# A graph layer's message: its high part as a second product out of PSUM, where it was a cast in SBUF

**Trace summary.** How to read it: one execution, slowest core, us unless ns; L and a number is a source line. 1 busy time by engine, 2 the same in 40 slices (tenths; PEclk the granted TensorE clock), 3 DMA queues, 4 the chain that set the end, 5 groups by cost and what they waited for, 6 DMA issues and landing times.

```text
span 3020.5 us, 45046 instructions
## 1 busy us (share of the span) xinstructions
PE 2189.1 (72%) x11486; PEld 1751.2 (58%) x11486; DVE 1706.8 (57%) x4601; ACT 1602.0 (53%) x2624; POOL 2246.3 (74%) x1619
## 2 busy tenths in 40 slices
PE   5976787777777777777777777877777777787345
PEld 4665565565556556556655655655665565566334
DVE  5655555556556555555655655555565565556387
ACT  4755565555555555555555655655555555555111
POOL 0287787877787887887877887778877778878744
PEclk9987888888888888888888888888888888888667
DMA  7866556555555555555555555565565565555465
GB/s 249 237 105 122 107 106 125 110 103 123 110 105 122 111 105 121 110 111 117 111 115 112 108 120 113 105 125 110 103 124 109 104 122 111 107 121 97 68 183 164
DMA packets 239018, 364.77 MB, mean 121 GB/s; under 512 B 63664, under 2 KB 165712, under 8 KB 238992
## 3 DMA queue, kind: packets, MB, share of 16 engines
q0 software_dynamic: 153504, 218.99, 42.4%
q1 hardware_dynamic: 80560, 125.26, 14.0%
q10 hardware_dynamic: 4928, 20.22, 1.8%
HBM read 234.68 MB, written 129.64 MB: 121 GB/s over the span
## 4 chain that ended last, share of the span: by engine, by line
issue 43%; POOL 30%; DMA 17%; DVE 3%; POOLq 1%; PE 0%; ACT 0%; ACTq 0%; DVEq 0%; SPq 0%
POOL work L454 17%; DMA agg<-work,target 17%; POOL agg L474 13%; DVE own L1012 1%; POOLq L299 1%; DVE st L823 0%; DVE yy L845 0%; DMA work<-agg 0%; DVE work L1003 0%; DVE yy L847 0%; POOLq L498 0%; POOLq L463 0%; POOLq L487 0%; PE z3a L692 0%; DVE newton L849 0%
## 5 line engine op out<-in xcount | busy, mean ns | idle before, releaser
L474 POOL DMA_INDIRECT agg<-work,target x784 | 1332.7, 1700 | 339.1 <-issue 249.2
L454 POOL DMA_INDIRECT work<-hn_tab,dst_c x784 | 842.7, 1075 | 301.9 <-issue 227.1
L759 PE MATMUL z3a<-a_p,f_p 128*128 128x512 f32 x1176 | 466.1, 547 | 314.0 <-DVE a_p L942 301.9
L600 ACT ACTIVATE stage<-z2a,b_sb 128x512 f32<-128x512 f32 x196 | 134.9, 688 | 961.6 <-DVE a_p L942 860.9
L929 DVE TENSOR_TENSOR target<-is_dup,src_c 128x8 int32<-128x8 f32 x98 | 16.4, 167 | 1061.3 <-DMA agg<-work,target 1061.3
L759 PEld LDWEIGHTS z3a<-a_p,f_p 128*128 128x128 f32 x1176 | 284.8, 254 | 493.3 <-issue 438.6
L942 DVE TENSOR_TENSOR a_p<-stage,a_p 128x512 fp32r<-128x512 f32 x784 | 504.9, 687 | 41.8 <-issue 19.9
L711 PE MATMUL z<-work,w_sb 128*128 128x512 f32 x196 | 155.7, 887 | 368.0 <-DVE work L911 368.0
L776 PE MATMUL wa<-f_p,a_p 128*128 128x256 f32 x2352 | 352.9, 296 | 0.0
L776 PE MATMUL wb<-f_p,a_p 128*128 128x256 f32 x2352 | 351.6, 295 | 0.0
L759 PE MATMUL z3b<-a_p,f_p 128*128 128x512 f32 x1176 | 349.9, 439 | 0.0
(11 more groups left out here) (138 smaller groups left out, 3465.1 us busy)
## 6 DMA issues: line engine op xcount, KB each, us to landing
src_r<-src_rows SPq DMA_DIRECT2D x98, 512.0 KB, 4.8
work<-dist SPq DMA_DIRECT2D x196, 128.0 KB
work<-env_d SPq DMA_DIRECT2D x196, 128.0 KB
work<-hn_tab,dst_c POOLq DMA_INDIRECT x784, 2.9
agg<-work,target POOLq DMA_INDIRECT x784
x_sb<-x SPq DMA_DIRECT2D x10, 640.0 KB, 7.0
agg<-own SPq DMA_DIRECT2D x10, 640.0 KB, 4.6
agg<-own POOLq DMA_DIRECT2D x10, 640.0 KB, 8.7
```

The lines of the kernel that those rows point to most:

```text
L454: pool.indirect_dma_start(out=hn_g[q][j // 2][:, (j % 2) * HID:(j % 2 + 1) * HID], out_offset=None, in_=hn_tab, in_offset=bass.IndirectOff ...
L474: pool.indirect_dma_start(out=agg[i], out_offset=bass.IndirectOffsetOnAxis(ap=target[q][:, j:j + 1], axis=0), in_=summed[q][j // 2][:, (j ...
L600: act.activation(a2[m], z2[m][:], ACT.Silu, bias=b23_sb[:, m:m + 1])
L759: i = nc.tensor.matmul(z3[m][:], f2_p[wi][:, kk, m * P:(m + 1) * P], a2_p[c1][ai][:, kk, :], start=kk + term == 0, stop=kk + term == 3)
```

**Timings so far.**

| what | value |
|---|---|
| median of 3 runs | 3019.06 us (3016.07 to 3021.1) |
| span of the profiled execution | 3020.5 us |
| PE busy | 2189.1 us, 72% |
| DVE (VectorE) busy | 1706.8 us, 57% |
| ACT (ScalarE) busy | 1602.0 us, 53% |
| POOL (GpSimd) busy | 2246.3 us, 74% |
| idle of DVE before `target` (line 929) | 1061.3 us, released by the DMA of scatters |
| chain that ended last | issue 43%, POOL 30%, DMA 17%, DVE 3% |

**Computes.**

```python
h   = relu(layernorm(x))
rbf = exp(-0.5 * ((d[:, None] - centers) / (abs(widths) + EPS_W)) ** 2) * env[:, None]
r   = silu(rbf @ rbf_w1 + rbf_b1) @ rbf_w2 + rbf_b2
W   = silu(silu(r @ filt_w1 + filt_b1) @ filt_w2 + filt_b2) @ filt_w3 + filt_b3
msg = (h[col] @ node_w + node_b) * W             # one row of 256 per edge
agg = segment_sum(msg, row, num_segments=6250)
g   = layernorm(h + agg) * ln_g + ln_b
return x + g * sigmoid(g @ gate_w + gate_b)
```

**Patch.** The high part is no longer cast from the message in SBUF: the product of PSUM and gathered rows is computed a second time, and written in fp32r. The semaphores of the two change places, so that `msg_ready` comes with the second product. The order becomes two products for each pair, then the two low parts.

```diff
-                    V.tensor_tensor(msg[pair][:], wps[pair][:], hn_g[q][s_half * 2 + pair], ALU.mult).then_inc(msg_ready, 1)
-
-
-                def high(pair):
-                    ve.wait_ge(msg_ready, c * 2 + pair + 1)
-                    V.tensor_copy(msg_p[s_half][pair][0][:], msg[pair][:]).then_inc(mhi_ready, 1)
+                    V.tensor_tensor(msg[pair][:], wps[pair][:], hn_g[q][s_half * 2 + pair], ALU.mult).then_inc(mhi_ready, 1)
+                    V.tensor_tensor(msg_p[s_half][pair][0][:], wps[pair][:], hn_g[q][s_half * 2 + pair], ALU.mult).then_inc(msg_ready, 1)
+
 
                 def low(pair):
                     hi, lo = msg_p[s_half][pair]
                     ve.wait_ge(mhi_ready, c * 2 + pair + 1)
+                    ve.wait_ge(msg_ready, c * 2 + pair + 1)
                     V.tensor_tensor(lo[:], msg[pair][:], hi[:].bitcast(F32), ALU.subtract).then_inc(mlo_ready, 1)
 
                 product(0)
-                high(0)
                 product(1)
                 low(0)
-                high(1)
                 low(1)
```

**Estimate beforehand.** GpSimd's serial gathers and scatters were taken to set the pace, VectorE's extra 89 us being hidden in idle time. About 60 us less stretching, kept as 50 us after returning waits, gave 2,969 us, range 2,915 to 3,025 us.

**Outcome.** The kernel needs nearly the same time, 0.26% more.

The kernel after took 3025.25 us (median of 20 runs, 3019.15 to 3037.17), the kernel before in the same comparison 3017.68 us (20 runs, 3009.89 to 3027.14). The ratio is 1.0026, with a 95% interval of 1.0015 to 1.0037: slower, by about 8 us. Forecast were 2,969 us.

The account below looks back on a forecast made before the run.

Parts of the forecast that it names:

- GpSimd sets the pace, and VectorE's longer work is paid from its idle time: Edge loop: 784 gathers and 784 scatters set the pace; VectorE's 89 us more come from 1,061 us idle, none reaching the end.
- The casts have 40% of the 153 us by which gathers and scatters are stretched, and 60 us go with them: GpSimd's gathers and scatters: some 40% of about 153 us stretching stands over VectorE casts; removing 392 casts gives about 60 us.
- The Trainium skill: SBUF ports: a cast can lock a pair GpSimd needs, an instruction with at most one SBUF input does not; no separate size.
- Other stretched ones lie over products and subtractions with both inputs in SBUF, which stay: Edge loop: other stretched gathers and scatters lie over two-SBUF-input VectorE instructions, which the change keeps; no separate size given.
- Some of the gain returns as waits for scatters: GpSimd's queue: two tables take turns, so some of about 60 us returns as waits for scatters' transfers; 50 us kept.
- The way to the other side that was named: VectorE's longer burst makes sums late for scatters, most of 89 us reaches the end: about 3,090 us; slower overall: 0.14.

**Why the prediction was wrong.**

**The main cause.** The change has two halves. The second product alone, in the old order, made the kernel 13 us faster (3004.51 us; ratio 0.9957, interval 0.9944 to 0.9971). The new order of the four products and two low parts then cost 21 us (3025.25 us), and that makes the change slower. It does so in every second superchunk (a group of 1,024 edges with eight gathers and eight scatters), and there, by the traces, as follows: the first of the two low subtractions, which now stand back to back, runs when GpSimd begins the third scatter, which is held up 0.41 us on average; its transfer then falls behind SyncE's loads, and the fifth scatter, which waits for it, begins 0.65 us later than with the second product in the old order. With the new order only in these superchunks the kernel took 3028.26 us, with the new order only in the others 2999.53 us.

**GpSimd sets the pace, and VectorE's longer work is paid from its idle time: right.** The work was 54 us longer, not 89. With the second product in the old order VectorE was busy 1778.5 us, 72 us more than before, and the kernel was 13 us faster. In the kernel after, the growth of GpSimd's busy and idle time at gathers and scatters, 7.9 us, is the growth of the span, 8.2 us.

**The casts have 40% of the 153 us by which gathers and scatters are stretched, and 60 us go with them: wrong, and the step that failed.** The share was read from coincidence: a gather of 1.48 us, begun at 1553.53, had a cast in its middle. But VectorE's timeline has this just before that cast:

```profile
1553.48 0.67 DVE L965 TENSOR_TENSOR msg_p<-work,msg_p 128x512 fp32r<-128x512 f32 x1
```

The gather started 0.05 us into this low subtraction, and ended 0.86 us after it; a held-up gather ends 0.85 us, and a scatter 1.45 us, after the instruction that held it up. Put down in this way over the trace of before, subtractions end 144 us of the 153 us, and casts 2.3 us. Without casts the stretching was 170.6 us, not 93. With each low part made by a cast in place of the subtraction, casts ended 9.1 us of stretching where the subtractions had ended 51.8. The mechanism was there, its size was not: a gather or scatter that began 0.04 us or more behind the start of a cast was held to its end (66 of 66 in the kernel before), but for 51 of these 66 no more than 0.02 us of the cast was left.

The Trainium skill (SBUF — State Buffer, "Who interferes with whom") was cited for casts that lock a port pair against GpSimd. The traces agree, by those 66 of 66, though the gather that the prediction named is no case of it. They agree as well with another sentence of that section, that a VectorE instruction with two SBUF inputs contends with a GpSimd instruction that reads SBUF: that sentence is the one that bears on 144 of the 153 us.

**Other stretched ones lie over products and subtractions with both inputs in SBUF, which stay: right, but the step from it was wrong.** The subtractions stayed, but the change moved them against GpSimd's queue. The prediction had no term for the new order, and took the stretching as a sum that can only shrink. In the superchunks where the fifth scatter waits, a stretch of 0.5 us between the third scatter and that wait was absorbed by the wait, while 0.41 us at the third scatter made the fifth one 0.65 us late.

**Some of the gain returns as waits for scatters: the right mechanism, with too little weight.** The prediction took off 10 us for it. In the eight kernels measured the wait for transfers runs from 53.5 to 103.6 us, and the stretching alone does not order the times: with nearly the same stretching (170.6 and 167.5 us) two kernels were 21 us apart.

**The way to the other side that was named**, VectorE's longer burst making the sums late, did not happen: with the low part as a third product out of PSUM, VectorE as busy as in the kernel after, the time was 2984.45 us.

What stays open: why the second product in the old order gains. In the superchunks where the fifth scatter waits, it begins 0.22 us earlier than in the kernel before, though the third is hardly held up in either (0.00 and 0.02 us). The wait itself falls from 1.64 to 0.93 us there, but 0.58 us of that is only longer hold-up of the gather and the scatter just ahead, which takes up the same time. In the other superchunks, 0.15 us shorter, the hold-up of the third scatter falls from 0.37 to 0.10 us; no run varied that alone.

**What to carry to other kernels.**

A long instruction on the pacing queue is put down to the instruction whose end it follows at a constant distance, not to the one that it overlaps; two clusters, 1.45 us for scatters and 0.85 us for gathers, told here that two-input subtractions did nearly all of it, and casts, which hold up just as fully, next to nothing. What an instruction costs the other engine depends on how often it is met and how much of it is left then, not only on whether it can block. Then ask where on the pacing queue a hold-up falls: here it was paid ahead of a transfer that a later instruction waits for, and not between that transfer and the wait. Two edits in one change (another instruction, another order) are worth timing apart: here one gave 13 us and the other took 21.

**What the runs showed of the hardware.**

- A gather or scatter issued by GpSimd and begun behind the start of a VectorE instruction of 128x512 with two SBUF inputs (0.68 us each) was held up to its end, mostly by up to 0.51 us (in the kernel before, 288 of the 289 that began 0.05 us or more behind it). Products out of PSUM with one SBUF input did not end a hold-up in the kernel after.
- Casts within SBUF (0.41 us) did the same: in three kernels all 142 gathers and scatters that began 0.04 us or more behind a cast's start were held to its end, and none of the 93 that began earlier. That came to only 2.3 us in the kernel before.
- While VectorE ran such subtractions back to back, GpSimd kept meeting them at the same point: 1.50 us for a gather and 2.10 us for a scatter, each with 0.30 us behind it, are three and four of the subtractions' 0.60 us steps. Once in the kernel after a scatter took 4.54 us and was held up past several in a row; that one is 3 us of its 170.6. With the low part as a third product out of PSUM 25 gathers took 2.31 to 2.50 us in this way.
- When one scatter ended 0.15 to 0.4 us later, its successor on the table began 0.4 to 0.65 us later: between 10 and 12 us behind the first scatter of such a superchunk GpSimd's queue had 2 to 11% of the DMA engines in the four kernels with the late successor and 36 to 41% in the four others. That the sharing of the engines is the cause is not shown.
